# A graph attention layer on 8 cores: epilogue constants in one load, maxima ahead of the second spread, a new tail order

## The chip, the cores and the metric

The kernel runs on 8 cores of one Trainium2 chip. Each core computes 1024 of the 8192 output rows and needs nothing from the others while it runs. The metric is the device time of one execution in microseconds, that of the slowest core. Three runs were taken before the change.

## The reference

`x` is 8192x128 in float32, `adj` an 8192x8192 matrix of zeros and ones (int32) with ones on the diagonal; `D` is 128.

```python
Wh = x @ W_w.T
si = Wh @ a1
sj = Wh @ a2
e = si[:, None] + sj[None, :]
e = where(e >= 0, e, 0.2 * e)
alpha = softmax(where(adj == 0, -1e9, e), axis=1)
agg = alpha @ Wh
elu = where(agg > 0, agg, expm1(agg))
y = x + elu
mu, var = mean(y), mean((y - mu) ** 2)          # over the 128 columns
out = (y - mu) * rsqrt(var + 1e-5) * gamma + beta
```

## The kernel before, in words

A core takes its 1024 rows as the columns of a transposed adjacency: 64 tiles of 128 source rows by 1024 own rows, 512 KB each. For tile `t` VectorE makes the weights of all edges in one instruction (`weights`, L575): the larger of a row factor (in PSUM, `p_one` or `p_two`) and a column factor `g_cols`, limited by the adjacency's bits. TensorE then multiplies the 8 blocks of 128 own rows with the table of the tile (`product`, L287): the features of `x`, scaled by ScalarE (`scale_tile`, L437), and one column more for the softmax's denominator. A product in float32 is two passes, so a tile is 16 rows of the profile. The sums stay in PSUM (`acc`), four banks for the parts `PARTS` = blocks 0-2, 3-4, 5-6 and 7.

The scores come from `x` and the vectors a1 and a2 folded into W (`own_score`, `score` on VectorE). A running maximum of the column scores keeps the exponentials in range. There are three stages of tiles, 0-15, 16-39 and 40-63. Ahead of stage 1 and 2 the maximum is renewed: `part_max` on VectorE gives one value per partition, `column_max` on TensorE (L293) spreads their transposition over all partitions, `whole_max` on VectorE (L545) reduces it; `gaps`, `rises` on VectorE and `factors`, `p_half` on ScalarE make the new factors, and `rescale` scales what the sums hold. Each engine's program is written out in order, so these steps stand between tiles at fixed places: `MAX_AT` and `X_AT` say behind which tile VectorE puts a maximum and the scoring of a group of four tiles of `x`. At the start, TensorE spreads the row scores of the own rows in two halves (`spread`, L282), with products of zeros between (`warm`).

All loads are issued by SyncE, in the order that `loads_of` gives: `x` groups 0-3, the first adjacency tile, then adjacency with `x` groups between, the epilogue's constants ("tail", behind tile 40: W transposed, gamma and beta, the last two read by all 128 partitions from one row), and the last `ENDS` = 12 tiles in two column spans, blocks 0-4 (`b`, 320 KB) and blocks 5-7 (`c`, 192 KB). There are 20 buffers for adjacency and 12 slots for weights.

The end: TensorE takes tiles 52-57 for blocks 0-4 as they come, waits for all 12 (`pe.wait_ge(end_ready, ENDS)`), and finishes block by block over tiles 58-63 (`end_block`, 12 passes). Then, part by part: ScalarE copies the sums out of PSUM (`take_sums`, L444), TensorE transposes them (`turn`, L331), ScalarE copies these (`take_turned`, L451), TensorE multiplies by W (`project`, L343), ScalarE makes the exponential and the positive part (L459, L465), scaled by the reciprocal of the denominator from VectorE (`invert`), and VectorE adds, normalizes and scales (`add_exponential` L610 to `scale` L654), with GpSimd's power for the standard deviation (L719). The tiles of span `c` are multiplied in between. Four stores follow.

Of the kernel before, what the change touches and what calls it, by code (L numbers as in the profile page):

```python
# [14 lines left out]
P = 128  # L15
N = 8192
D = 128
# [23 lines left out]
X_AT = {0: 4, 2: 5, 4: 6, 6: 7, 8: 8, 10: 9, 14: 10, 18: 11, 22: 12, 26: 13, 30: 14, 34: 15}  # L41
# [3 lines left out]
def loads_of():  # L45

    order = [f"x{n}" for n in range(FIRST_GROUPS)] + ["a0"]
    for t in range(1, NT - ENDS):
        if t - 1 in X_AT:
            order.append(f"x{X_AT[t - 1]}")  # L50
        order.append(f"a{t}")
        if t == 40:
            order.append("tail")
# [18 lines left out]
def gat_kernel(nc, x_flat, adj_t, a_and_w, w_t, gamma, beta, out):  # L72

    ctx = ExitStack()
    with ctx:
# [19 lines left out]
        wt_sb = sb("wt_sb", [P, D])  # L95
        gamma_sb = sb("gamma_sb", [P, D])
        beta_sb = sb("beta_sb", [P, D])
# [26 lines left out]
        v_ps = p_two[:, 0:2 * D]  # L124

# [10 lines left out]
        tail_loaded = sem("tail_loaded")  # L136
        adj_loaded = [sem(f"adj_loaded{k}") for k in range(BUFS)]
# [80 lines left out]
        def _(sp):  # L218
# [19 lines left out]
            def load_tail():  # L238
                sp.dma_start(wt_sb[:, :], w_t).then_inc(tail_loaded, 16)
                sp.dma_start(gamma_sb[:, :], gamma.partition_broadcast(P)).then_inc(tail_loaded, 16)  # L240
                sp.dma_start(beta_sb[:, :], beta.partition_broadcast(P)).then_inc(tail_loaded, 16)
# [24 lines left out]
        def _(pe):  # L266
# [28 lines left out]

            def tile(t):
# [15 lines left out]
            def end_block(b):  # L312
                for t in range(NT - BY_BLOCK, NT):
                    mm = product(t, b)
                mm.then_inc(block_done, 1)
# [18 lines left out]
            def project(k):  # L334
# [3 lines left out]
                pe.wait_ge(tail_loaded, 16 * 3)  # L338
# [16 lines left out]
            spread(0)  # L355
            warm(2)
            spread(1)
            warm(2)
            column_max(0)
            warm(10)  # L360
            clear()
            for t in range(NT - ENDS):
                if t - 2 in MAX_AT:
                    column_max(MAX_AT[t - 2])
# [6 lines left out]
            for b in range(4):  # L371
                end_block(b)
            turn(0)
            end_block(4)
            project(0)
            for t in range(NT - ENDS, NT - BY_BLOCK):
                end_tile(t, 1)
                if t == NT - ENDS + 1:
                    turn(1)
                if t == NT - ENDS + 3:  # L380
# [4 lines left out]
            end_block(7)  # L385
            turn(2)
            turn(3)
# [4 lines left out]
        def _(act):  # L392
# [87 lines left out]
            for t in range(1, STAGES[0][1]):  # L480
                scale_tile(t)
            for s in (1, 2):
# [17 lines left out]
            take_sums(2)  # L500
# [276 lines left out]
```

## Time and profile before

| | us |
|---|---|
| Median of 3 runs | 158.3 |
| Range of the runs | 157.29 to 158.3 |
| The profiled execution | 158.32 |
| Its span, slowest core (core 7) | 156.5 |
| Its spans over the cores | 149.3 to 156.5 |

The span runs from the first to the last instruction of a core. In the profiled execution 1.82 us lie outside the slowest core's span. Times in the rows below are microseconds from the start of a core's span; PE is TensorE's products, PEld its weight loads, DVE is VectorE, ACT ScalarE, SP SyncE. On core 7 TensorE is busy for 134.2 us (86%), VectorE for 114.2 us (73%), ScalarE for 38.6 us (25%); 38.76 MB are moved, 248 GB/s on average.

### The profile page before, as it was taken

The page shows a single profiled execution, that of the slowest core. Times are in us where ns is not written, and L with a number is a line of the kernel's source. Part 1 is how long each engine was busy: PE and PEld are TensorE (multiplying, and loading weights), DVE is VectorE, ACT ScalarE, POOL GpSimd, SP SyncE. Part 2 cuts the span into 40 slices and gives each one's busy share as a digit, 9 for nine tenths or more (in the row PEclk, how much of TensorE's full clock was granted, in tenths as well). Part 3 has the DMA queues.
Part 4 walks back from the last instruction along what each step waited for, and adds up shares of the span by engine and source line. Part 5 has one row for each costly group of instructions (what it writes and reads, how often), then busy time and mean ns, then how long its engine had stood idle before and what let it go on. Part 6 is the DMA issues. An engine that isn't in the chain of part 4 may idle for free.

```text
span 156.5 us, 2929 instructions; the slowest of 8 cores (149.3 to 156.5 us)
## 1 busy us (share of the span) xinstructions
PE 134.2 (86%) x1103; PEld 127.9 (82%) x1103; DVE 114.2 (73%) x296; ACT 38.6 (25%) x126; POOL 4.0 (3%) x12
## 2 busy tenths in 40 slices
PE   5829899999989999999999996999999179999500
PEld 2615799999979999999999986999999179999400
DVE  0585899994999887968875918796687598061893
ACT  3015920000259900000000689100000000341520
POOL 2000000000000000000000000000000000011111
PEclk9995999999999999999999999999999956999955
DMA  6799999999999999999995499999999970000111
GB/s 99 214 303 327 311 327 315 326 341 330 351 312 302 316 320 352 342 314 320 327 338 162 109 308 324 372 309 197 286 316 310 270 282 33 0 0 4 50 34 50
DMA packets 14926, 38.76 MB, mean 248 GB/s; under 512 B 1600, under 2 KB 4672, under 8 KB 14912
## 3 DMA queue, kind: packets, MB, share of 16 engines
q1 hardware_dynamic: 14912, 38.58, 78.3%
q8 instruction: 9, 0.15, 0.3%
q14 instruction: 5, 0.04, 0.1%
HBM read 38.04 MB, written 0.52 MB: 246 GB/s over the span
## 4 chain that ended last, share of the span: by engine, by line
PE 52%; DMA 21%; DVE 16%; issue 5%; ACT 2%; POOL 1%; SPq 1%; POOLq 0%; DVEq 0%; ACTq 0%
PE acc L287 47%; DMA adj_sb<-adj_t 21%; DVE wgt L575 6%; DVE junk L529 3%; PE acc L275 2%; DVE agg L558 1%; DVE junk L517 1%; DVE work L654 1%; ACT work L459 1%; PE p_one L282 1%; PE p_two L343 1%; ACT p_one L396 1%; DVE stats L627 1%; DVE top L545 1%; PE p_two L351 1%
## 5 line engine op out<-in xcount | busy, mean ns | idle before, releaser
L287 PE MATMUL acc<-x_sb,wgt 128*128 128x129 f32 x896 | 105.9, 280 | 6.9 <-DVE wgt L575 6.7
L287 PEld LDWEIGHTS acc<-x_sb,wgt 128*128 128x128 f32 x896 | 103.9, 196 | 8.2 <-DVE wgt L575 7.8
L575 DVE SCALAR_TENSOR_TENSOR wgt<-p_one,g_cols,adj_sb 128x1024 f32<-128x1024 f32 (+3 forms) x53 | 52.4, 1020 | 11.9 <-DMA adj_sb<-adj_t 11.0
L575 DVE SCALAR_TENSOR_TENSOR wgt<-p_two,g_cols,adj_sb 128x1024 f32<-128x1024 f32 x24 | 30.3, 1281 | 5.1 <-DMA adj_sb<-adj_t 5.0
L437 ACT ACTIVATE x_sb<-x_sb,q_cols 128x128 f32<-128x128 f32 x56 | 16.9, 414 | 0.1
L287 PE MATMUL acc<-own_scaled,wgt 128*128 128x129 f32 x128 | 14.7, 276 | 0.6 <-DVE wgt L575 0.6
L287 PEld LDWEIGHTS acc<-own_scaled,wgt 128*128 128x128 f32 x128 | 14.5, 192 | 0.8 <-DVE wgt L575 0.8
L529 DVE CUSTOM_DVE_ANT_0 junk<-x_sb,work 128x128 f32<-128x128 f32 x64 | 14.6, 289 | 0.3 <-DVE wgt L575 0.3
L403 ACT ACTIVATE g_cols<-gap 128x24 f32<-128x24 f32 (+1 forms) x3 | 0.6, 215 | 49.3 <-DVE gap L550 49.3
L444 ACT COPY sums<-acc 128x258 f32<-128x258 f32 (+2 forms) x4 | 1.5, 375 | 41.0 <-PE acc L287 41.0
L275 PE MATMUL acc<-zeros 128*128 128x387 bf16 x25 | 7.9, 474 | 1.9 <-POOL zeros L727 1.9
L610 DVE SCALAR_TENSOR_TENSOR work<-work,x_sb 128x256 f32<-128x256 f32 (+2 forms) x4 | 1.7, 426 | 7.7 <-ACT work L459 7.7
L275 PEld LDWEIGHTS acc<-zeros 128*128 128x128 bf16 x25 | 3.4, 138 | 4.6 <-issue 2.6
L719 POOL TENSOR_TENSOR rstd<-var_eps,minus_half 128x2 f32<-128x2 f32 (+2 forms) x4 | 2.9, 716 | 149.4 <-DVE var_eps L638 149.4
L517 DVE CUSTOM_DVE_ANT_0 junk<-x_sb,work 128x128 f32<-128x128 f32 x8 | 1.8, 287 | 5.7 <-ACT work L469 5.7
L529 DVE DVE_READ_ACCUMULATOR2_ANT s_cols<- 128x1 f32 x64 | 5.5, 85 | 0.0
L282 PEld LDWEIGHTS p_one<-ident,si_cols 128*128 128x128 f32 x16 | 1.9, 189 | 4.3 <-DVE si_cols L517 4.3
L282 PE MATMUL p_one<-ident,si_cols 128*128 128x128 f32 x16 | 2.3, 288 | 3.5 <-DVE si_cols L517 3.5
L431 ACT ACTIVATE acc<-acc,shrink 128x129 f32<-128x129 f32 x16 | 4.3, 358 | 1.3 <-PE acc L287 1.3
L545 DVE TENSOR_REDUCE top<-p_two 128x1 f32<-128x128 f32 x2 | 0.6, 291 | 4.2 <-PE p_two L293 4.2
L396 ACT ACTIVATE p_one<-agg 128x512 f32<-128x512 f32 x4 | 2.4, 597 | 3.3 <-DVE agg L558 3.3
L558 DVE TENSOR_SCALAR agg<-si_sb,top 128x512 f32<-128x512 f32 x6 | 2.9, 482 | 0.0
(54 smaller groups left out, 44.7 us busy)
## 6 DMA issues: line engine op xcount, KB each, us to landing
adj_sb<-adj_t SPq DMA_DIRECT2D x52, 512.0 KB, 17.7
x_sb<-x_flat SPq DMA_DIRECT2D x16, 258.0 KB, 15.1
adj_sb<-adj_t SPq DMA_DIRECT2D x12, 320.0 KB, 17.4
adj_sb<-adj_t SPq DMA_DIRECT2D x12, 192.0 KB, 11.7
out<-work SPq DMA_DIRECT2D x2, 128.0 KB, 1.8
out<-work SPq DMA_DIRECT2D x1, 192.0 KB, 2.1
aw_sb<-a_and_w SPq DMA_DIRECT2D x1, 65.0 KB, 2.2
wt_sb<-w_t SPq DMA_DIRECT2D x1, 64.0 KB, 14.4
```

The costliest lines, as they stand in the source:

```text
L275: nc.tensor.matmul(acc[:, n % BANKS, 0:3 * DB], zeros[:, 0:P], zeros[:, :], start=True, stop=True, skip_group_check=True)
L282: mm = nc.tensor.matmul(p_one[:, b * P:(b + 1) * P], si_cols[:, b:b + 1].broadcast_to([P, P]), ident[:, :], start=True, stop=True)
L287: return nc.tensor.matmul(acc_of(b), wgt[:, t % SLOTS, b * P:(b + 1) * P], table_of(t), start=False, stop=t == NT - 1, skip_group_check=True)
L396: nc.scalar.activation((p_one, p_two)[s % 2][:, halves(h)], rise[:, halves(h)], ACT.Exp, scale=SLOPE - 1.0).then_inc(p_ready, 1)
L431: nc.scalar.activation(acc_of(b), acc_of(b), ACT.Copy, scale=shrink[:, s, b:b + 1]).then_inc(rescaled, 1)
L437: nc.scalar.activation(table_of(t)[:, 0:D], x_sb[:, t, 0:D], ACT.Copy, scale=q_cols[:, t:t + 1]).then_inc(scaled, 1)
L517: ins = nc.vector.tensor_tensor_reduce(junk[:, 2 + h, k, :], x_sb[:, b, 0:D], v1_row, 1.0, 0.0, ALU.mult, ALU.add, si_cols[:, b:b + 1])
L529: ins = nc.vector.tensor_tensor_reduce(junk[:, n % 2, k, :], x_sb[:, t, 0:D], v2_row, 1.0, 0.0, ALU.mult, ALU.add, s_cols[:, t:t + 1])
L545: nc.vector.reduce_max(top_of(s), max_ps_of(s), AX_X).then_inc(top_ready, 1)
L558: nc.vector.tensor_scalar(rise[:, halves(h)], si_sb[:, halves(h)], top_of(s), 0.0, ALU.add, ALU.max).then_inc(rise_ready, 1)
L575: return nc.vector.scalar_tensor_tensor(out=wgt[:, t % SLOTS, part], in0=(p_one, p_two)[s % 2][:, part], scalar=g_cols[:, t:t + 1], in1=ad ...
L719: nc.gpsimd.tensor_tensor(rstd[:, b0:b1], var_eps[:, b0:b1], minus_half[:, b0:b1], ALU.pow).then_inc(rstd_ready, 1)
```

## The change

- W transposed, gamma and beta come in one array of 128 rows of 130 floats, gamma and beta as columns, with one load behind tile 4. Ahead of tile 8 TensorE spreads the two columns over all partitions (`widen_rows`), and ScalarE copies them to SBUF at the end of stage 0's tables; VectorE waits for that copy instead of the loads.
- At the start TensorE does `column_max(0)` ahead of `spread(1)`. The products of zeros are 24 instead of 25: 6, 2 and 5 behind the first spread where 2, 2 and 10 stood.
- `column_max` of the later stages stands one tile earlier on TensorE. The first five groups of `x` that are loaded between tiles are loaded and scored one tile later.
- The tail: a transposition no longer follows a whole block but 8 of its 12 passes, the first projection stands inside block 4, and part 1's turn and projection follow tiles 52 and 53 of span `c` instead of 53 and 55. ScalarE makes part 1's exponentials ahead of the sums of part 2. VectorE inverts the denominators of the next part ahead of the statistics of the present one.

```diff
@@ -38,7 +38,7 @@
 XB = 4
 GROUPS = [(t, XB) for t in range(0, NT, XB)]
 FIRST_GROUPS = STAGES[0][1] // XB
-X_AT = {0: 4, 2: 5, 4: 6, 6: 7, 8: 8, 10: 9, 14: 10, 18: 11, 22: 12, 26: 13, 30: 14, 34: 15}
+X_AT = {1: 4, 3: 5, 5: 6, 7: 7, 9: 8, 10: 9, 14: 10, 18: 11, 22: 12, 26: 13, 30: 14, 34: 15}
 MAX_AT = {10: 1, 34: 2}
 
 
@@ -49,7 +49,7 @@
         if t - 1 in X_AT:
             order.append(f"x{X_AT[t - 1]}")
         order.append(f"a{t}")
-        if t == 40:
+        if t == 4:
             order.append("tail")
     for c in range(len(SPANS)):
         order += [f"{'bc'[c]}{t}" for t in range(NT - ENDS, NT)]
@@ -69,7 +69,7 @@
     return next(k for k, (b0, b1) in enumerate(PARTS) if b < b1)
 
 
-def gat_kernel(nc, x_flat, adj_t, a_and_w, w_t, gamma, beta, out):
+def gat_kernel(nc, x_flat, adj_t, a_and_w, w_t_and_rows, out):
 
     ctx = ExitStack()
     with ctx:
@@ -92,9 +92,8 @@
         num_t = sb("num_t", [P, OWN, D])
         si_sb = sb("si_sb", [P, ROWS])
         aw_sb = sb("aw_sb", [P, 2 + D])
-        wt_sb = sb("wt_sb", [P, D])
-        gamma_sb = sb("gamma_sb", [P, D])
-        beta_sb = sb("beta_sb", [P, D])
+        wgb_sb = sb("wgb_sb", [P, D + 2])
+        wide_sb = sb("wide_sb", [P, 2, D])
         ident = sb("ident", [P, P])
         zeros = sb("zeros", [P, 3 * DB], BF16)
         s_cols = sb("s_cols", [P, NT])
@@ -122,6 +121,9 @@
         rise = agg[:, :, :].rearrange("p b k -> p (b k)")
         v1_row, v2_row = (work[:, n, :] for n in range(2))
         v_ps = p_two[:, 0:2 * D]
+        wide_ps = p_two[:, 0:2 * D]
+        wt_sb = wgb_sb[:, 0:D]
+        gamma_sb, beta_sb = (wide_sb[:, n, :] for n in range(2))
 
         def max_ps_of(s):
 
@@ -134,6 +136,8 @@
         w_loaded = sem("w_loaded")
         x_loaded = [sem(f"x_loaded{n}") for n in range(len(GROUPS))]
         tail_loaded = sem("tail_loaded")
+        rows_wide = sem("rows_wide")
+        rows_ready = sem("rows_ready")
         adj_loaded = [sem(f"adj_loaded{k}") for k in range(BUFS)]
         late_loaded = [sem(f'late_loaded{k}') for k in range(ENDS)]
         consts_ready = sem("consts_ready")
@@ -236,9 +240,7 @@
                 sp.dma_start(adj_sb[:, t % BUFS, span(c)], adj_t[t, :, span(c)]).then_inc(end_sem(t, c), 16)
 
             def load_tail():
-                sp.dma_start(wt_sb[:, :], w_t).then_inc(tail_loaded, 16)
-                sp.dma_start(gamma_sb[:, :], gamma.partition_broadcast(P)).then_inc(tail_loaded, 16)
-                sp.dma_start(beta_sb[:, :], beta.partition_broadcast(P)).then_inc(tail_loaded, 16)
+                sp.dma_start(wgb_sb[:, :], w_t_and_rows).then_inc(tail_loaded, 16)
 
             def store(k):
                 b0, b1 = PARTS[k]
@@ -293,6 +295,15 @@
                 nc.tensor.matmul(max_ps_of(s), top[:, 2 * s:2 * s + 1].broadcast_to([P, P]), ident[:, :],
                                  start=True, stop=True).then_inc(max_done, 1)
 
+            def widen_rows():
+
+                pe.wait_ge(tail_loaded, 16)
+                for n in range(2):
+                    mm = nc.tensor.matmul(wide_ps[:, n * D:(n + 1) * D],
+                                          wgb_sb[:, D + n:D + n + 1].broadcast_to([P, P]), ident[:, :],
+                                          start=True, stop=True)
+                mm.then_inc(rows_wide, 1)
+
             def tile(t):
                 if t > 0:
                     pe.wait_ge(e_ready, t + 1)
@@ -309,10 +320,11 @@
                         mm.then_inc(part_used, 1)
                 mm.then_inc(used, 1)
 
-            def end_block(b):
-                for t in range(NT - BY_BLOCK, NT):
-                    mm = product(t, b)
-                mm.then_inc(block_done, 1)
+            def end_block(b, n0=0, n1=BY_BLOCK):
+                for n in range(n0, n1):
+                    mm = product(NT - BY_BLOCK + n, b)
+                if n1 == BY_BLOCK:
+                    mm.then_inc(block_done, 1)
 
             def end_tile(t, c):
 
@@ -335,7 +347,7 @@
                 b0, b1 = PARTS[k]
 
                 pe.wait_ge(num_t_ready, k + 1)
-                pe.wait_ge(tail_loaded, 16 * 3)
+                pe.wait_ge(tail_loaded, 16)
                 if k in (1, 3):
 
                     pe.wait_ge(pos_ready, PARTS[k // 2][1])
@@ -353,37 +365,43 @@
             mm.then_inc(v_done, 1)
             warm(4)
             spread(0)
+            warm(6)
+            column_max(0)
             warm(2)
             spread(1)
-            warm(2)
-            column_max(0)
-            warm(10)
+            warm(5)
             clear()
             for t in range(NT - ENDS):
-                if t - 2 in MAX_AT:
-                    column_max(MAX_AT[t - 2])
+                if t - 1 in MAX_AT:
+                    column_max(MAX_AT[t - 1])
+                if t == 8:
+                    widen_rows()
                 tile(t)
 
             pe.wait_ge(scaled, NT)
             for t in range(NT - ENDS, NT - BY_BLOCK):
                 end_tile(t, 0)
             pe.wait_ge(end_ready, ENDS)
-            for b in range(4):
+            for b in range(3):
                 end_block(b)
+            end_block(3, 0, 4)
             turn(0)
-            end_block(4)
+            end_block(3, 4, BY_BLOCK)
+            end_block(4, 0, 2)
             project(0)
+            end_block(4, 2, BY_BLOCK)
             for t in range(NT - ENDS, NT - BY_BLOCK):
                 end_tile(t, 1)
+                if t == NT - ENDS:
+                    turn(1)
                 if t == NT - ENDS + 1:
-                    turn(1)
-                if t == NT - ENDS + 3:
                     project(1)
             pe.wait_ge(end_ready, 2 * ENDS)
             end_block(5)
             end_block(6)
-            end_block(7)
+            end_block(7, 0, 4)
             turn(2)
+            end_block(7, 4, BY_BLOCK)
             turn(3)
             project(2)
             project(3)
@@ -479,6 +497,9 @@
             join(0)
             for t in range(1, STAGES[0][1]):
                 scale_tile(t)
+            act.wait_ge(rows_wide, 1)
+            nc.scalar.copy(wide_sb[:, :, :].rearrange("p n k -> p (n k)"), wide_ps).then_inc(rows_ready, 1)
+            act.wait_ge(rows_ready, 1)
             for s in (1, 2):
                 t0, t1 = STAGES[s]
                 factors(s)
@@ -497,9 +518,9 @@
             exponential(0)
             positive(0)
             take_turned(1)
-            take_sums(2)
             exponential(1)
             positive(1)
+            take_sums(2)
             take_sums(3)
             take_turned(2)
             take_turned(3)
@@ -695,18 +716,18 @@
                 for t in range(NT - ENDS, NT):
                     end_tile(t, c)
 
-            dve.wait_ge(tail_loaded, 16 * 3)
+            dve.wait_ge(rows_ready, 1)
             invert(0)
             for k in range(len(PARTS)):
                 add_exponential(k)
                 if k > 0:
                     scale(k - 1)
                 add_positive(k)
+                if k + 1 < len(PARTS):
+                    invert(k + 1)
                 statistics(k)
                 moments(k)
                 variance(k)
-                if k + 1 < len(PARTS):
-                    invert(k + 1)
                 centre(k)
             scale(len(PARTS) - 1)
 
@@ -738,10 +759,9 @@
     x_flat = given("x_flat", [NT * P * DB])
     adj_t = given("adj_t", [NT, P, ROWS], I32)
     a_and_w = given("a_and_w", [D, 2 + D])
-    w_t = given("w_t", [D, D])
-    gamma, beta = (given(name, [D]) for name in ("gamma", "beta"))
+    w_t_and_rows = given("w_t_and_rows", [D, D + 2])
     out = nc.dram_tensor("out", [ROWS, D], F32, kind="ExternalOutput").ap()
-    gat_kernel(nc, x_flat, adj_t, a_and_w, w_t, gamma, beta, out)
+    gat_kernel(nc, x_flat, adj_t, a_and_w, w_t_and_rows, out)
 
 
 def kernel(x, adj, L0_gnn_W_w, L0_gnn_a1, L0_gnn_a2, L0_gnn_gamma, L0_gnn_beta):
@@ -755,9 +775,8 @@
 
     shared = {
         "a_and_w": np.concatenate([np.stack([np.asarray(L0_gnn_a1), np.asarray(L0_gnn_a2)], axis=1), w], axis=1),
-        "w_t": np.ascontiguousarray(w.T),
-        "gamma": np.ascontiguousarray(L0_gnn_gamma),
-        "beta": np.ascontiguousarray(L0_gnn_beta),
+        "w_t_and_rows": np.concatenate(
+            [w.T, np.stack([np.asarray(L0_gnn_gamma), np.asarray(L0_gnn_beta)], axis=1)], axis=1),
     }
     maps = []
     for c in range(CORES):
```

## Rows read from the trace of the kernel before

**Rows 1.** All cores: span in us and mean granted clock; three of eight.

```profile
core 0: 149.4 us, clock 0.955
...
core 1: 155.0 us, clock 0.951
...
core 7: 156.5 us, clock 0.943
```

**Rows 2.** The chain that ended last, core 7: start, us, what; two pieces.

```profile
89.92 17.02 DMA adj_sb<-adj_t
...
109.14 16.06 DMA adj_sb<-adj_t
```

**Rows 3.** TensorE's timeline, cores 7, 1, 3, 5: products behind the last wait [idle before].

```profile
126.23 8.35 PE L287 MATMUL acc<-x_sb,wgt 128*128 128x129 f32 x48 [4.31 <-DVE wgt L575]
...
125.76 7.27 PE L287 MATMUL acc<-x_sb,wgt 128*128 128x129 f32 x48 [4.55 <-DVE wgt L575]
...
121.58 7.26 PE L287 MATMUL acc<-x_sb,wgt 128*128 128x129 f32 x48 [1.85 <-DVE wgt L575]
...
122.09 5.63 PE L287 MATMUL acc<-x_sb,wgt 128*128 128x129 f32 x48 [1.00 <-DVE wgt L575]
```

**Rows 4.** Stretches, cores 7, 7, 7, 1, 0; ends: clock, DMA share, GB/s.

```profile
82.00:92.00 10.00, 9.94 (x86) 9.53 (x85) 6.56 (x11) 4.50 (x16) 0.00 (x0) 1.00 0.58 171
92.00:104.00 12.00, 10.30 (x93) 10.11 (x92) 8.34 (x7) 6.55 (x23) 0.00 (x0) 1.00 1.00 343
...
125.20:131.90 6.70, 5.67 (x26) 5.67 (x27) 6.61 (x13) 0.00 (x0) 0.00 (x0) 0.50 0.50 186
...
82.00:92.00 10.00, 9.94 (x88) 9.68 (x87) 6.56 (x11) 3.30 (x11) 0.00 (x0) 1.00 0.55 175
...
82.00:92.00 10.00, 9.94 (x88) 9.68 (x87) 6.69 (x12) 3.30 (x11) 0.00 (x0) 1.00 0.88 273
```

**Rows 5.** Core 7, SyncE's timeline: the first adjacency issue behind the constants.

```profile
74.32 1.06 SPq L229 DMA_DIRECT2D adj_sb<-adj_t  x1
```

**Rows 6.** VectorE's timeline, core 7: first maximum, tiles 11-12, last maximum, tile 41.

```profile
13.09 0.29 DVE L545 TENSOR_REDUCE top<-p_two 128x1 f32<-128x128 f32 x1 [2.02 <-PE p_two L293]
...
34.57 2.58 DVE L575 SCALAR_TENSOR_TENSOR wgt<-p_one,g_cols,adj_sb 128x1024 f32<-128x1024 f32 x2
...
84.01 0.29 DVE L545 TENSOR_REDUCE top<-p_one 128x1 f32<-128x128 f32 x1 [2.65 <-PE p_one L293]
...
93.96 1.28 DVE L575 SCALAR_TENSOR_TENSOR wgt<-p_one,g_cols,adj_sb 128x1024 f32<-128x1024 f32 x1 [3.28 <-DMA adj_sb<-adj_t]
```

**Rows 7.** DMA issues, core 7: count, KB each, median us from issue to landing.

```profile
wt_sb<-w_t SPq DMA_DIRECT2D x1, 64.0 KB, 14.4
gamma_sb<-gamma SPq DMA_DIRECT2D x1, 64.0 KB, 16.4
beta_sb<-beta SPq DMA_DIRECT2D x1, 64.0 KB, 19.5
```

**Rows 8.** TensorE's timeline, core 7: tiles 1-7, tiles 8-11, the last spread of maxima.

```profile
19.17 12.78 PE L287 MATMUL acc<-own_scaled,wgt 128*128 128x129 f32 x112 [0.58 <-DVE wgt L575]
31.78 7.31 PE L287 MATMUL acc<-x_sb,wgt 128*128 128x129 f32 x64
...
83.58 0.39 PE L293 MATMUL p_one<-ident,top 128*128 128x128 f32 x2
```

**Rows 9.** ScalarE's timeline in the tail, core 7.

```profile
136.28 0.38 ACT L444 COPY sums<-acc 128x258 f32<-128x258 f32 x1 [0.86 <-PE acc L287]
...
136.96 0.88 ACT L459 ACTIVATE work<-p_two,rden 128x128 f32<-128x128 f32 x3 [0.29 <-PE p_two L343]
...
138.51 0.37 ACT L451 COPY num_t<-p_two 128x256 f32<-128x256 f32 x1
...
144.59 0.63 ACT L459 ACTIVATE work<-p_two,rden 128x128 f32<-128x128 f32 x2
...
148.11 0.63 ACT L459 ACTIVATE work<-p_one,rden 128x128 f32<-128x128 f32 x2 [1.50 <-DVE rden L604]
```

## The prediction

> **What bounds the kernel now.** I read the cores first: core 7 sets the time with 156.5 us, core 1 needs 155.0, core 0 only 149.4 [rows 1]. The same program on the same sizes differs by 7 us, so something that not every core pays equally lies on the path. The chain of waits of core 7 names it: before the last block of products it runs through two transfers of adjacency of 17.02 and 16.06 us [rows 2]. TensorE's own timeline then shows where the transfers hurt. It works without a pause for most of the span and stops once, ahead of the products of the last 12 tiles: 4.31 us on core 7, 4.55 on core 1, 1.85 on core 3, 1.00 on core 5 [rows 3]. The 48 products behind this stop take 8.35, 7.27, 7.26 and 5.63 us in the same order: where TensorE stood for 1.85 us or more the granted clock is 0.50, the 1.2 GHz level, for a while [rows 3, 4].
>
> Why does the adjacency come late? The DMA rate by stretches: on core 7 it is 343 GB/s after 92 us, but 171 GB/s from 82 to 92 us, with the DMA engines busy 0.58 of that time. Core 1 shows 175, core 0 273 [rows 4]. Nothing is short of issues there: the adjacency tile behind the hole was issued at 74.32 us [rows 5], and VectorE still waits 3.28 us for it, until 93.96 [rows 6]. What stands ahead of it in the queue are the three loads of the epilogue, 64 KB each, which land 14.4, 16.4 and 19.5 us after their issue [rows 7]. Two of them read the same 512 bytes 128 times. So the hole is the price of those loads: 10 x (1 - 171/343) = 5.0 us of lost transfer on core 7, 4.9 on core 1, 2.0 on core 0, and their own 196 KB at 343 GB/s add 0.57 everywhere.
>
> **The change, part by part.**
>
> *One load for three, early.* It takes out 5.0 + 0.57 = 5.6 us of DMA time on core 7, 5.5 on core 1, 2.6 on core 0. It adds one load of 128 rows of 520 B behind tile 4. No row shows that load in a full queue, so I bound it: below by its bytes, 66.6 KB at 343 GB/s = 0.2 us; above by a third of the hole of core 7, 1.86 us. I take 0.5, near the lower end, because reads of the same 512 B, the odd thing about two of the three, are gone. A gain below 0.2 is excluded, since the bytes must move. Net for the arrival of the last wide tiles: -5.1 us on core 7, -5.0 on core 1, -2.1 on core 0. On SyncE's queue one issue is added among the first tiles and three go from about 70 us on; issues run more than 14 us ahead of landings [rows 7], which hides both.
>
> The Trainium skill, page "DMA: Bandwidth & Descriptors", section "How a descriptor splits into AXI transactions", says that a row which doesn't begin on 256 B fetches what lies ahead of it as well. Rows 520 B apart mostly don't; by that a row costs up to 24 beats for 16, an estimate from that page, and the upper bound of 1.86 us would be 2.8 and the end 0.9 us later. No run before shows it.
>
> *Spreading by PE.* Four passes on TensorE ahead of tile 8, one copy on ScalarE. The nearest row: two passes of this shape, for a maximum, take 0.39 us [rows 8], so four at most 0.8, on TensorE at a place where it is not what ends last (below). ScalarE's copy of 128x256 is nearest to the sums' copy of 128x258, 0.38 us [rows 9], and lies between the first and the second stage's table rows, where ScalarE waits for VectorE. Cover gone, they cost 1.2 us together. The new wait of TensorE for the load holds everything behind tile 8; that is about 30 us, and even a load as slow as the slowest of the three (19.5 us from issue [rows 7], issued at 9) is there by 28.5.
>
> *Start.* The maxima's transposition now stands ahead of the second row-score spread, so VectorE's wait of 2.02 us at 13.09 [rows 6] goes; next in line is ScalarE's copy of the second half, which moves the first weights by about 1.0 us. The first scoring, four reductions on VectorE, moves from behind tile 0 to behind tile 1. Together with five warming products fewer after the spread, tile 1, which TensorE starts at 19.17 [rows 8], could start about 2.2 us earlier. This doesn't last: by tile 11, whose weights VectorE begins at 34.57 and ends at 35.85 [rows 6], the lead is 1.3 us: TensorE's 64 passes of tiles 8 to 11 run from 31.78 [rows 8], so the last 16 begin at about 37.1. And VectorE lives on arriving tiles there, half a microsecond later than before because of the new load. I count 0.4 to 1.3 us for TensorE.
>
> *Maxima one tile earlier.* VectorE's wait of 2.65 us at 84.01 [rows 6], and the one like it at the change of stage before, shrink by a tile, 1.8 us. TensorE gains a few tenths at each change of stage.
>
> So TensorE would come to the last wait of the main loop at about 118.9 instead of 121.9 us on core 7: 1.7 us that it stood for the hole itself, 1.0 from the start, 0.3 from the maxima. The tiles come at 126.23 - 5.1 = 121.1. **The transfers still end last**: the gains of start and maxima are worth nothing at the end, and TensorE waits some 2.2 us. That is above the 1.85 us after which core 3's clock fell, so I keep a fall of the clock, in the shape of core 1: 7.27 us for 48 products, 1.1 less than core 7 had.
>
> *New order of the tail.* Against it: the projection of part 1 now follows 12 products after its sums are complete, and ScalarE does the exponentials and positive parts of part 0 before it hands out the turned sums of part 1. By the rows: sums copied from 136.28, exponentials from 136.96, turned sums at 138.51 and 0.37 long [rows 9]. In the new order the exponentials begin 0.27 us after the sums (the projection is already there), the turned sums are out 0.27 + 1.55 + 0.37 = 2.2 us after the sums' copy begins, or 2.4 after block 4 ends; TensorE gets there after two rounds of 6 products (0.70 each, from 48 in 5.63 [rows 3]) and a turn of 0.22, 1.6 us. It waits 0.8 to 0.9 us, with 60 products queued behind. For it: part 1's exponentials no longer stand behind the sums of part 2 (ScalarE begins them at 144.59, behind these sums), and the exponentials of part 2 no longer wait 1.50 us for VectorE's reciprocals [rows 9]: next is the projection itself, at about 147.1 instead of 148.11. The rest is VectorE work in a row, and GpSimd's power of part 2 takes back a quarter: -0.8. Sum of the tail: +0.1.
>
> **Sum.** Core 7: 156.5 - 5.1 - 1.1 + 0.1 = 150.4. Core 1: 155.0 - 5.0 + 0.1 = 150.1. Core 0 would fall to about 147.5. The profiled execution took 158.32 us, 1.82 more than its span and equal to the median of 158.3. Forecast: 150.4 + 1.8 = **152.2 us**.
>
> **Rivals.**
>
> 1. The clock doesn't fall, because the wait gets shorter than on core 3 (1.85 us) and nearer to core 5 (1.00): 7.27 - 5.63 = 1.6 less, 150.6 us. For it: 2.2 us is close to the edge. Chance 0.20.
>
> 2. The new load is dear, 1.86 us, and the wait ahead of the second projection lets the clock fall a second time (1.6): 152.2 + 1.4 + 1.6 = 155.2 at most. For it: ScalarE's order; against it: core 5 stood 1.00 us without harm. Chance 0.19.
>
> 3. Every 64 KB load costs about the same, 2.6/3 = 0.87 us as on core 0, and the rest of the hole of cores 1 and 7 has another cause, which stays. Then 2 x 0.87 = 1.7 us go, the long wait and its slow clock stay, and the time is 158.3 - 1.7 + 0.1 = 156.7. Against it: the hole opens and closes with these three loads on every core whose stretch I read. Chance 0.06. The Trainium skill, page "DMA: Bandwidth & Descriptors", section "Measured (HBM→SBUF, 128 partitions, SWDGE, issued from GpSimd)", gives 0.95 us for 64 KB; by that two loads fewer are 1.9 us and the time 156.5. Core 0's 0.87 agrees, the 1.86 of core 7 does not.
>
> 4. Slower than before: the hole moves to the front with the load. Place: the DMA queue behind tile 4, where VectorE has only a few tiles in hand. If the one load takes as long as all three did, 5.6 us, the last wide tiles come when they came before, and nothing is won; from there every microsecond counts fully, and at 8 us TensorE's stop begins 2.4 us later: 158.3 + 2.4 + 0.1 = 160.8. For it only that no row shows the load at this place; against it that its rows lie apart. Chance 0.03.
>
> **How the numbers follow.** Forecast 0.50, rivals 0.20, 0.19, 0.06, 0.03, and 0.02 for no change by causes unnamed. The low end is rival 1 with the load at 0.2 and no wait in the tail: 150.6 - 0.3 - 0.9 = 149.4. The high end is rival 2, 155.2, given as 155.4. The range leaves out rivals 3 and 4 and holds about 0.87 of the cases. One per cent, 1.6 us, is about what a measurement of this kernel can tell from no change. Faster by more than that are the forecast, rivals 1 and 2 and half of rival 3: 0.92; within it the other half and the unnamed causes: 0.05; slower 0.03.
>
> **What would show it.** The DMA rate of 82 to 92 us should be near 340 GB/s on all cores, and the cores' spans should lie closer together. A dip after tile 4, at about 20 us, prices the new load. VectorE's wait ahead of tile 41 should be gone. TensorE's stop before the last 12 tiles should be near 2 us and the granted clock behind it 0.50 for some microseconds; full clock there is rival 1. In the tail TensorE should stand about 0.9 us ahead of the second projection, and VectorE's first addition of part 2 should come 3.5 instead of 4.5 us after the sums of part 2 are taken. I am wrong if the rate between 82 and 92 us stays low without the three loads, if the stop at the last wait is as long as now, or if TensorE starves from tile 5 on.

## The result, and the profile after

The changed kernel takes 150.69 us (median of 4 runs, 148.8 to 152.25) beside 158.05 for the kernel before (157.29 to 158.3): ratio 0.950 [0.941, 0.960], some 7.4 us less. The forecast was 152.2, in a range of 149.4 to 155.4. The profiled execution is the longest of the four: 152.25 us, 1.75 more than its span of 150.5. It lies 2.3% above the fastest of them and counts as a slow run, so the ratio is that of the other three.

The cores of the profiled execution (span, mean granted clock), of which four stand here:

```profile
core 0: 146.7 us, clock 0.980
core 1: 149.2 us, clock 0.975
core 2: 150.5 us, clock 0.972
...
core 7: 147.6 us, clock 0.987
```

They answer to [rows 1]. The cores lay between 149.3 and 156.5 us and now lie between 146.2 and 150.5; core 7, which set the time, no longer does. Where it gained, the stretches show; the last three columns are the granted clock, the DMA share and GB/s. Cores 7, 1 and 0 of the changed kernel, in this order:

```profile
16.00:24.00 8.00, 7.73 (x67) 7.36 (x66) 7.96 (x26) 3.32 (x12) 0.00 (x0) 1.00 0.97 317
82.00:92.00 10.00, 10.00 (x90) 9.86 (x90) 9.31 (x14) 6.17 (x22) 0.00 (x0) 1.00 1.01 317
...
104.00:112.00 8.00, 8.00 (x74) 8.00 (x74) 6.49 (x7) 0.00 (x0) 0.00 (x0) 1.00 0.99 311
...
82.00:92.00 10.00, 10.00 (x90) 9.86 (x89) 9.49 (x13) 6.65 (x24) 0.00 (x0) 1.00 1.01 332
...
82.00:92.00 10.00, 10.00 (x90) 9.85 (x89) 9.50 (x12) 6.46 (x22) 0.00 (x0) 1.00 1.01 335
104.00:112.00 8.00, 8.00 (x74) 8.00 (x73) 5.58 (x7) 0.00 (x0) 0.00 (x0) 1.00 0.97 306
```

The hole of 171, 175 and 273 GB/s [rows 4] is filled: the eight cores move 304 to 335 GB/s there, a little under the 340 that I had named. Of VectorE's wait of 3.28 us [rows 6], waits of 0.35 to 0.66 us are left between 88 and 98 us on core 7. Between 16 and 24 us, where the new load now travels, no new hole opens: 317 to 326 GB/s on the eight cores. One stretch I had not read before I predicted, 104 to 112 us, belongs here as well. In the kernel before, on core 7:

```profile
104.00:112.00 8.00, 8.00 (x74) 8.00 (x73) 5.69 (x5) 0.00 (x0) 0.00 (x0) 1.00 0.96 234
```

234 GB/s there became 311; on core 0, 263 became 306.

Next come TensorE's rows at the last wait of the main loop and in the tail. First the passes behind that wait on cores 7, 1, 5 and 2, then on cores 1 and 2 the second projection and the 56 passes behind it:

```profile
119.76 5.18 PE L289 MATMUL acc<-x_sb,wgt 128*128 128x129 f32 x44 [1.47 <-DVE wgt L596]
...
119.83 6.82 PE L289 MATMUL acc<-x_sb,wgt 128*128 128x129 f32 x44 [2.03 <-DVE wgt L596]
...
119.52 6.82 PE L289 MATMUL acc<-x_sb,wgt 128*128 128x129 f32 x44 [2.53 <-DVE wgt L596]
...
119.53 5.18 PE L289 MATMUL acc<-x_sb,wgt 128*128 128x129 f32 x44 [1.47 <-DVE wgt L596]
...
131.72 0.71 PE L355 MATMUL p_two<-wgb_sb,num_t 128*128 128x128 f32 x4 [0.71 <-ACT num_t L469]
132.27 6.42 PE L289 MATMUL acc<-x_sb,wgt 128*128 128x129 f32 x56
...
131.39 0.82 PE L355 MATMUL p_two<-wgb_sb,num_t 128*128 128x128 f32 x4 [2.32 <-ACT num_t L469]
132.01 7.99 PE L289 MATMUL acc<-x_sb,wgt 128*128 128x129 f32 x56
```

The stop of core 7 is 1.47 us instead of 4.31 [rows 3] and ends at 119.76 instead of 126.23. The 44 passes behind it (before, the 48 that the prediction calls products, since a transposition now stands four passes earlier) take 5.18 us on cores whose clock holds, 6.82 on cores 1 and 5. On core 2 the clock holds here and falls later, behind a wait of 2.32 us ahead of the second projection: its 56 passes take 7.99 us, core 1's 6.42. Core 2 sets the time of this execution. No other trace shows a fall at this place: core 6 of the changed kernel's second profile, further down, waits 1.64 us there and keeps its clock. The stretches say the same of the clock; core 1 behind the last wait, then core 2 behind the second projection:

```profile
121.00:125.00 4.00, 4.00 (x23) 4.00 (x23) 3.81 (x8) 0.00 (x0) 0.00 (x0) 0.57 0.36 130
...
131.90:135.40 3.50, 3.50 (x19) 3.50 (x19) 3.25 (x16) 1.14 (x4) 0.90 (x1) 0.52 0.00 0
```

Why core 2 waits stands on VectorE and ScalarE. These are rows of VectorE's timeline of core 2, then of core 1: the last six or ten weights, and the reciprocals.

```profile
125.80 3.24 DVE L596 SCALAR_TENSOR_TENSOR wgt<-p_one,g_cols,adj_sb 128x384 f32<-128x384 f32 x6 [1.04 <-DMA adj_sb<-adj_t]
...
129.15 0.17 DVE L625 RECIPROCAL rden<-den 128x3 f32<-128x3 f32 x1
...
121.57 5.34 DVE L596 SCALAR_TENSOR_TENSOR wgt<-p_one,g_cols,adj_sb 128x384 f32<-128x384 f32 x10 [0.19 <-issue]
...
127.02 0.18 DVE L625 RECIPROCAL rden<-den 128x3 f32<-128x3 f32 x1
```

ScalarE's timeline of core 2:

```profile
129.42 0.88 ACT L477 ACTIVATE work<-p_two,rden 128x128 f32<-128x128 f32 x3 [1.52 <-DVE rden L625]
...
130.93 0.41 ACT L469 COPY num_t<-p_two 128x256 f32<-128x256 f32 x1
...
139.14 0.37 ACT L462 COPY sums<-acc 128x258 f32<-128x258 f32 x1 [5.75 <-PE acc L289]
```

The transfers of span `c` came late on core 2, VectorE takes the reciprocals of part 0 behind their weights, and ScalarE's exponentials, for which the turned sums of part 1 now wait, start 1.52 us late. On core 1 the reciprocals are there in time.

### The profile page after: what moved, and what is told of

It is laid out like the page before. It is cut to its first block, busy times and chain, and to the rows that moved or that the text cites. A ratio compares the mean times of both kernels' runs of the same rounds, so it can differ in the third digit from the quotient of the medians.

```text
span 150.5 us, 2935 instructions; the slowest of 8 cores (146.2 to 150.5 us)
## 1 busy us (share of the span) xinstructions
PE 132.4 (88%) x1106; PEld 126.6 (84%) x1106; DVE 114.5 (76%) x296; ACT 39.0 (26%) x127; POOL 4.1 (3%) x12
## 4 chain that ended last, share of the span: by engine, by line
DMA 35%; PE 31%; SPq 15%; DVE 10%; issue 4%; ACT 2%; POOL 0%; POOLq 0%; DVEq 0%; ACTq 0%
DMA adj_sb<-adj_t 35%; PE acc L289 30%; DVE wgt L596 7%; SPq L233 6%; SPq L226 5%; SPq L240 4%; ACT work L477 1%; DVE junk L550 1%; DVE work L675 1%; PE p_two L355 1%; ACT agg L483 1%; POOL rstd L740 0%; SPq L243 0%; DVE agg L579 0%; PE p_one L355 0%
## 5 line engine op out<-in xcount | busy, mean ns | idle before, releaser
L289 PE MATMUL acc<-x_sb,wgt 128*128 128x129 f32 x896 | 104.3, 278 | 2.1 <-DVE wgt L596 2.1
L289 PEld LDWEIGHTS acc<-x_sb,wgt 128*128 128x128 f32 x896 | 102.8, 194 | 3.0 <-DVE wgt L596 2.6
L289 PE MATMUL acc<-own_scaled,wgt 128*128 128x129 f32 x128 | 15.3, 278 | 1.0 <-DVE wgt L596 1.0
L277 PE MATMUL acc<-zeros 128*128 128x387 bf16 x24 | 6.2, 399 | 1.9 <-POOL zeros L748 1.9
L277 PEld LDWEIGHTS acc<-zeros 128*128 128x128 bf16 x24 | 2.7, 117 | 3.7 <-POOL zeros L748 1.9
L355 PE MATMUL p_two<-wgb_sb,num_t 128*128 128x128 f32 x12 | 2.0, 293 | 2.3 <-ACT num_t L469 2.3
L622 DVE TENSOR_SCALAR den<-sums 128x2 f32<-128x2 f32 (+2 forms) x4 | 0.6, 160 | 4.4 <-ACT sums L462 4.4
L355 PEld LDWEIGHTS p_two<-wgb_sb,num_t 128*128 128x128 f32 x12 | 1.6, 192 | 2.5 <-ACT num_t L469 2.5
```

Of the source, the lines that this page charges most:

```text
L277: nc.tensor.matmul(acc[:, n % BANKS, 0:3 * DB], zeros[:, 0:P], zeros[:, :], start=True, stop=True, skip_group_check=True)
L289: return nc.tensor.matmul(acc_of(b), wgt[:, t % SLOTS, b * P:(b + 1) * P], table_of(t), start=False, stop=t == NT - 1, skip_group_check=True)
L355: mm = nc.tensor.matmul(blocks_of(k, proj_ps[k])[:, b - b0, :], num_t[:, b, :], wt_sb[:, :], start=True, stop=True)
```

## The experiments

Each ratio is to the kernel before, timed on the same chip in the same series of runs; the kernel before took 158.12 us beside the first four, 159.68 beside the next four, 157.24 beside the last three.

**The kernel before, gamma and beta lying 128 times in memory.** Nothing else differs: three loads of the same size at the same place.

```diff
-                sp.dma_start(gamma_sb[:, :], gamma.partition_broadcast(P)).then_inc(tail_loaded, 16)
-                sp.dma_start(beta_sb[:, :], beta.partition_broadcast(P)).then_inc(tail_loaded, 16)
+                sp.dma_start(gamma_sb[:, :], gamma).then_inc(tail_loaded, 16)
+                sp.dma_start(beta_sb[:, :], beta).then_inc(tail_loaded, 16)
```

> The kernel before, but gamma and beta lie 128 times in memory, so the three loads behind tile 40 keep their place, number, rows of 512 B and bytes, and no row is read twice. If reads of the same 512 B made the hole: 320 to 345 GB/s in 82 to 92 us on all cores, VectorE's wait ahead of tile 41 gone, last wide tiles about 4.5 us earlier on the cores that waited most, 152 to 154 us. If loads of short rows cost that anywhere: the rate stays at 170 to 275 GB/s and the time at 157 to 158.5.

150.70 us, ratio 0.9535 [0.9504, 0.9567]. The stretches of core 7:

```profile
82.00:92.00 10.00, 9.95 (x88) 9.68 (x87) 6.97 (x13) 3.58 (x12) 0.00 (x0) 1.00 0.98 306
104.00:112.00 8.00, 8.00 (x74) 8.00 (x73) 5.17 (x6) 0.00 (x0) 0.00 (x0) 1.00 0.99 293
```

TensorE's timeline around the last wait, cores 0 and 1:

```profile
120.69 5.63 PE L287 MATMUL acc<-x_sb,wgt 128*128 128x129 f32 x48 [0.55 <-DVE wgt L575]
...
115.73 10.77 PE L287 MATMUL acc<-x_sb,wgt 128*128 128x129 f32 x95
```

The hole is filled on all eight cores (303 to 315 GB/s, where I had put 320 to 345 on record), the stretch from 104 to 112 us is higher too, and the stop is gone on every core but core 0, where 0.55 us are left; TensorE is the bound to the end, and the time is below the 152 to 154 us on record. So the hole was the two loads whose 128 partitions read one 512-byte row, not the bytes and not the number of loads. Within the intervals this edit alone gives the whole gain of the change.

**One load and the spread, front and tail as before.** From the changed kernel, `X_AT`, the order at the start, the place of the maxima and the tail are put back:

```diff
-X_AT = {1: 4, 3: 5, 5: 6, 7: 7, 9: 8, 10: 9, ...}
+X_AT = {0: 4, 2: 5, 4: 6, 6: 7, 8: 8, 10: 9, ...}
...
-            warm(6)
-            column_max(0)
             warm(2)
             spread(1)
-            warm(5)
+            warm(2)
+            column_max(0)
+            warm(10)
...
-                if t - 1 in MAX_AT:
-                    column_max(MAX_AT[t - 1])
+                if t - 2 in MAX_AT:
+                    column_max(MAX_AT[t - 2])
```

> Only the one load behind tile 4 with its spread by TensorE and ScalarE's copy; start, scoring, maxima and tail as before. If the transfers alone set the end, as forecast: 149 to 152 us, equal to the changed kernel within 1 us; TensorE, which starts 2 us later, stops less long ahead of the last 12 tiles (under 1.5 us). If start and maxima count at the end: 152.5 to 154.

150.95 us, 0.9544 [0.9513, 0.9575], and again no stop of TensorE ahead of the last 12 tiles. With the experiment above as its neighbour it prices the new load, since their fronts are the same: between 16 and 24 us the cores 0, 1 and 7 move 322, 318 and 308 GB/s with it and 329, 334 and 334 without it, which is 0.2, 0.4 and 0.6 us of transfer (0.3 on the mean of the eight cores, 317 against 329), and its own 0.2 comes on top.

**The changed kernel with the three old loads behind tile 4**, and no spread:

```diff
-                sp.dma_start(wgb_sb[:, :], w_t_and_rows).then_inc(tail_loaded, 16)
+                sp.dma_start(wt_sb, w_t).then_inc(tail_loaded, 16)
+                sp.dma_start(gamma_sb, gamma.partition_broadcast(P)).then_inc(tail_loaded, 16)
+                sp.dma_start(beta_sb, beta.partition_broadcast(P)).then_inc(tail_loaded, 16)
```

> The changed kernel with the three loads of before behind tile 4 instead of the one, and no spread by TensorE. If the hole goes with the loads: a dip to below 250 GB/s somewhere between 16 and 32 us, VectorE waiting several us for tiles 5 to 8, the last wide tiles 2 to 6 us later than in the changed kernel, 153 to 158 us. If the place made the hole: no dip, 150 to 151.5 us.

155.68 us, 0.9843 [0.9812, 0.9875]: 5 us slower than with the one load (150.69). Its stretches on core 1 and, for the first of them, on core 0:

```profile
16.00:24.00 8.00, 7.73 (x67) 7.36 (x67) 6.57 (x22) 3.29 (x12) 0.00 (x0) 1.00 0.90 154
82.00:92.00 10.00, 10.00 (x92) 10.00 (x91) 8.68 (x19) 0.94 (x3) 0.00 (x0) 1.00 1.02 337
...
16.00:24.00 8.00, 7.73 (x67) 7.36 (x66) 7.75 (x23) 3.31 (x12) 0.00 (x0) 1.00 0.92 273
```

and VectorE on core 1:

```profile
27.61 1.28 DVE L584 SCALAR_TENSOR_TENSOR wgt<-p_one,g_cols,adj_sb 128x1024 f32<-128x1024 f32 x1 [5.00 <-DMA adj_sb<-adj_t]
```

The hole goes where the loads go, and is about as deep there: 154 on core 1, 273 on core 0. It is rival 4's mechanism, and the changed kernel escapes it because its load has a row for each partition.

**The changed kernel with the old tail:**

```diff
-            for b in range(3):
+            for b in range(4):
                 end_block(b)
-            end_block(3, 0, 4)
             turn(0)
-            end_block(3, 4, BY_BLOCK)
-            end_block(4, 0, 2)
+            end_block(4)
             project(0)
-            end_block(4, 2, BY_BLOCK)
...
-                if t == NT - ENDS:
-                    turn(1)
                 if t == NT - ENDS + 1:
+                    turn(1)
+                if t == NT - ENDS + 3:
                     project(1)
...
+            take_sums(2)
             exponential(1)
             positive(1)
-            take_sums(2)
```

(and VectorE's reciprocals behind the variance again).

> The changed kernel with the order of the tail of before on TensorE, ScalarE and VectorE. By the forecast's sum (a wait of 0.9 us ahead of the second projection against 0.8 us won behind the last product) the two are equal: 150 to 151.5 us. If the wait ahead of the projection also lets the clock fall, as on the slowest core of the changed kernel's profile (2.32 us there), the old order is 1 to 2 us faster in its slow cores: 149 to 150. If the wait costs nothing: 151.5 to 152.5.

150.57 us, 0.9498 [0.9454, 0.9541], against 0.950 [0.941, 0.960] for the change itself: the new order of the tail is worth nothing that these runs can tell, which leaves about 1% either way. TensorE at the last wait, cores 3 and 6:

```profile
120.63 5.62 PE L289 MATMUL acc<-x_sb,wgt 128*128 128x129 f32 x48 [1.58 <-DVE wgt L592]
...
119.73 7.25 PE L289 MATMUL acc<-x_sb,wgt 128*128 128x129 f32 x48 [2.54 <-DVE wgt L592]
```

**The changed kernel again**, as the base of the next three, unedited.

> The changed kernel once more, beside the three that follow. 149 to 152 us, with the slowest core one on which the granted clock fell to 0.50 behind a wait of TensorE: ahead of the last 12 tiles (over about 1.9 us) or ahead of the second projection (over 0.7 us). If the spread of its runs has another cause, the slowest core shows full clock from 17 us to the end of the products.

152.69 us, 0.9565 [0.9531, 0.9599]. The time is above the range on record, in a series in which the kernel before is longer too. Cores 2 and 5:

```profile
121.70 5.18 PE L289 MATMUL acc<-x_sb,wgt 128*128 128x129 f32 x44 [2.27 <-DVE wgt L596]
...
120.90 6.74 PE L289 MATMUL acc<-x_sb,wgt 128*128 128x129 f32 x44 [2.23 <-DVE wgt L596]
```

Core 5, with the shorter of the two stops, loses its clock and sets the time (150.2 us of span), as expected; core 2 keeps it.

**The second projection three tiles and more later, the first reciprocals ahead of the last six weights:**

```diff
-                if t == NT - ENDS + 1:
+                if t == NT - ENDS + 5:
                     project(1)
...
                 for t in range(NT - ENDS, NT):
+                    if c == 1 and t == NT - BY_BLOCK:
+                        invert(0)
                     end_tile(t, c)
```

> The changed kernel with part 1's projection behind tile 57 of span c instead of 53, and VectorE's first reciprocals ahead of its last six weights of span c. If the wait ahead of that projection is a loss of 0.7 to 2.3 us on TensorE, as the trace of the changed kernel shows, it goes on all cores and the last products end 0.7 us earlier or more: spans of 145.5 to 148.5 us, the time 0.7 to 1.5 us under the changed kernel. If the wait is made up later by shorter ones (as the forecast's sum had it, plus 0.1): equal within 0.4 us.

151.85 us, 0.9502 [0.9477, 0.9527]. The wait ahead of the second projection is gone on every core, and the clock still falls on three of eight behind the last wait, which now set the time. Cores 4 and 3:

```profile
121.41 6.82 PE L289 MATMUL acc<-x_sb,wgt 128*128 128x129 f32 x44 [1.87 <-DVE wgt L596]
...
120.83 5.18 PE L289 MATMUL acc<-x_sb,wgt 128*128 128x129 f32 x44 [2.12 <-DVE wgt L596]
```

**Eight products of zeros ahead of the last wait**, into a tile that nobody reads then:

```diff
+WARM_LAST = 8
...
+            for n in range(WARM_LAST):
+                nc.tensor.matmul(p_two[:, 0:3 * DB], zeros[:, 0:P], zeros[:, :], start=True, stop=True,
+                                 skip_group_check=True)
             pe.wait_ge(end_ready, ENDS)
```

> The changed kernel with eight products of zeros more, into PSUM that nobody reads, between TensorE's last tile of span b that comes singly and its wait for all 12: 1.3 us of work inside a stop of 0.8 to 2.5 us. If the fall of the clock behind that stop sets the slowest core: the 44 products behind it take 5.2 us on every core, and the time is 1 to 1.6 us under the changed kernel, or less where the second wait lets the clock fall. If not: equal, or up to 0.5 us slower, as on the cores with the shortest stop.

151.6 us, 0.9489 [0.9462, 0.9516]. Core 1:

```profile
118.87 1.48 PE L386 MATMUL p_two<-zeros 128*128 128x387 bf16 x8
120.18 5.08 PE L290 MATMUL acc<-x_sb,wgt 128*128 128x129 f32 x44
...
130.72 0.71 PE L356 MATMUL p_two<-wgb_sb,num_t 128*128 128x128 f32 x4 [1.10 <-ACT num_t L473]
```

The 44 passes take 5.08 to 5.18 us on all eight cores; the wait ahead of the second projection stays (0.70 to 1.32 us).

**Both edits together**, timed beside the three above and again beside the two below.

> Both: the late projection with early reciprocals, and the eight products of zeros. If the two waits and the clock behind them are what is left: full clock from 17 us to the last product on all cores, spans of 145 to 146.5 us, 147 to 148.5 us in all, and less spread between runs. If the arrival of the last wide tiles alone is left: 149 to 150.5.

150.54 us, 0.9418 [0.9383, 0.9452]. The granted clock is 1.00 from 18 us to the last product on all eight cores, and of the two waits only 0.64 us on core 1, behind the zeros, are left. The ratio is the lowest of this series, but the time is at the upper end of the 149 to 150.5 us on record for a kernel in which the arrival of the last wide tiles is left, and not in 147 to 148.5; the kernel before took 159.68 us beside it.

> The late projection, the early reciprocals and the eight products of zeros once more, beside the two above: ratio to the kernel before 0.938 to 0.946, as in its first run.

148.12 us (147.93 to 148.93), 0.9430 [0.9404, 0.9455]. This version beats both kernels, the changed one by the ratios of the series before (0.9418 against 0.9565). Its core 7:

```profile
80.39 37.72 PE L290 MATMUL acc<-x_sb,wgt 128*128 128x129 f32 x332
117.95 1.48 PE L386 MATMUL p_two<-zeros 128*128 128x387 bf16 x8
119.44 5.18 PE L290 MATMUL acc<-x_sb,wgt 128*128 128x129 f32 x44
```

**The old front with the late projection**, no zeros at the end: the front edits of the second experiment on top of the late projection.

> One load behind tile 4, the tail with the late projection and the early reciprocals, but start, scoring and maxima as before, and no extra products of zeros. TensorE should come to its wait for the last 12 tiles at about 120.5 us instead of 118, with a stop under 1 us and full clock behind it. If the earlier start is worth nothing because the transfers end last: within 0.7 us of the same kernel with the new front and eight products of zeros (e9). If start and maxima are worth their 2 us at the end: 1.5 to 2.5 us slower than that.

150.12 us, 0.9549 [0.9525, 0.9573]. Core 7:

```profile
84.74 41.06 PE L289 MATMUL acc<-x_sb,wgt 128*128 128x129 f32 x360
```

TensorE never stops here, it only arrives later, and its clock is 1.00 on all cores, so that zeros have no stop to fill. Beside the version with both edits, in the same series, the old front costs 2.0 us: the front's gain is real, and hidden in the changed kernel by what is late next.

**The kernel before with one of the two broadcasts left:**

```diff
-                sp.dma_start(beta_sb[:, :], beta.partition_broadcast(P)).then_inc(tail_loaded, 16)
+                sp.dma_start(beta_sb[:, :], beta).then_inc(tail_loaded, 16)
```

> The kernel before with beta lying 128 times in memory and gamma still read by 128 partitions from one row. If each such read costs its part of the hole: the rate in 82 to 92 us lies between, near 250 GB/s on the cores that had 175, the stop ahead of the last 12 tiles is about 2 us, and the time 153 to 155.5 us. If one alone makes the whole hole (two only queue behind each other): 157 to 158.5. If one is free: 150.5 to 151.5.

152.48 us, 0.9688 [0.9659, 0.9717]. Core 1's stretch, and in a second fence its TensorE:

```profile
82.00:92.00 10.00, 9.94 (x87) 9.57 (x85) 7.21 (x12) 4.01 (x14) 0.00 (x0) 1.00 0.97 254
```

```profile
121.49 5.63 PE L287 MATMUL acc<-x_sb,wgt 128*128 128x129 f32 x48 [1.05 <-DVE wgt L575]
```

254 GB/s lies between 175 with two broadcasts and 312 with none, and on the mean of the eight cores 268 lies between 222 and 311: each has its share, about half. Single cores scatter from 221 to 333. The time came lower than I had put on record: TensorE arrives so late with the old front that stops of 0.34 to 1.78 us are left on five cores and none on three, and no clock is lost behind them.

## Why the prediction was right, and where it was not

**The cause of the hole** was right, and the first experiment shows it. It also confirms which loads: not all three, but the two that broadcast. Rival 3 (every load costs the same) falls with the same run: with three loads of separate rows the stretch from 82 to 92 us moves 306 GB/s on core 7 and 312 on core 1. The Trainium skill, page "DMA: Bandwidth & Descriptors", section "Measured (HBM→SBUF, 128 partitions, SWDGE, issued from GpSimd)", gives 0.95 us for 64 KB, by which three would cost 2.9 us. The trace is cheaper: beside the changed kernel, which moves 317 and 332 there, 10 x (1 - 306/317) = 0.35 and 10 x (1 - 312/332) = 0.6 us are lost, with 0.57 for the bytes 0.9 to 1.2 us for the three. This is an estimate: the changed kernel's own cores differ by as much in that stretch (304 to 335 GB/s).

**The size of the hole** is the first term that was mis-sized: -5.1 us forecast for core 7's last wide tiles, -6.5 measured (126.23 to 119.76); -5.0 and -5.9 on core 1. The bytes were right and the rate was not. By the forecast 1.75 MB come late (5.1 us at 343 GB/s). Core 7 moved 1.81 MB in the 6.5 us between the start of the last wide tile's weights in the changed kernel (118.80) and in the kernel before (125.30), but at 279 GB/s, as the first row shows. The other two are the stretch from the hole up to there, before and after:

```profile
118.80:125.30 6.50, 3.11 (x28) 2.92 (x27) 4.43 (x7) 0.00 (x0) 0.00 (x0) 0.98 0.97 279
...
82.00:118.80 36.80, 35.04 (x308) 34.44 (x307) 25.67 (x28) 11.06 (x38) 0.00 (x0) 1.00 0.88 268
...
82.00:118.80 36.80, 36.28 (x323) 35.95 (x322) 30.04 (x34) 11.05 (x38) 0.00 (x0) 1.00 0.98 312
```

That is 9.86 against 11.48 MB, 1.62 MB short, of which the hole makes 10 x (317 - 171) = 1.46 MB. The second dip takes another 8 x (311 - 234) = 0.62 MB, but the stretches beside it give 0.47 MB back (343 against 322 GB/s from 92 to 104 us, 320 against 293 from 112 to 120). Why the rate is low there I can't say: at a DMA share of 0.96 issues were not short. The three old loads moved to the front leave 271 to 275 GB/s from 104 to 112 us on cores 0, 1 and 7, and without any broadcast the first experiment has 278 to 294 on the eight cores from 112 to 120. It stays open.

**The new load at 0.5 us** held: 0.4 to 0.8 by the second experiment, 0.5 on the mean of the cores. The bound of 1.86 us was not reached. The rule on unaligned rows that I had set against it (the Trainium skill, page "DMA: Bandwidth & Descriptors", section "How a descriptor splits into AXI transactions") would have added its 0.9 us only at that bound. What part of the 0.2 to 0.6 us beyond the bytes is alignment no run here tells apart. The spread by TensorE took 0.61 us against the 0.8 I allowed and held nothing up: ScalarE stood 11.26 us for it on core 7, but its next step, at 37.71 us, stood another 6.76 for VectorE.

**Start and maxima.** Tile 1 starts at 17.07 us on core 7 (19.17 before [rows 8]; 17.0 expected), and TensorE reaches the last wait there at 118.3 where I had 118.9. "Worth nothing at the end" holds for the changed kernel, where the transfers end last, within what the second and fourth experiments, old and new front with the old tail, can tell (0.9544 against 0.9498, overlapping intervals). As a property of the edit it is wrong: with the waits behind it removed the same front is worth 2.0 us.

**The stop and the clock** is the step that failed. "Above the 1.85 us after which core 3's clock fell" made one core's stop into a bound. Core 7's stop was 1.47 instead of 2.2 us and its clock held, so its 44 passes took 5.18 us. For 48 passes full speed saves 8.35 - 5.63 = 2.7 us where I had allowed 1.1. That is rival 1's case on this core. That the median of 150.69 meets rival 1's 150.6 is partly luck: by that number core 7's span would be 148.8 us, and it is 147.6, while in the trace the longest cores are others, on which the clock did fall. Nor is there one bound: stops of 2.12, 2.19 and 2.27 us kept the clock, stops of 1.87, 1.95 and 2.03 lost it. Which core falls changes from run to run, and a fall costs about 1.6 us (6.82 - 5.18).

**The tail** was right in sum and wrong in one wait. The wait ahead of the second projection is 0.70 to 0.86 us on six cores, as forecast. I took VectorE's reciprocals to be in time; on core 0 they are 0.42 us late for ScalarE, and the wait is 1.24, on core 2 they are 1.52 late, and it is 2.32, with a slow clock behind it worth 7.99 - 6.42 = 1.57. This is rival 2's second fall, without its dear load, and on this core of this trace alone. The gain was as forecast: core 2's sums of part 2 are taken at 139.14 us, and VectorE's first addition of that part is this row of its timeline,

```profile
142.70 0.42 DVE L631 SCALAR_TENSOR_TENSOR work<-work,x_sb 128x256 f32<-128x256 f32 x1 [1.47 <-ACT work L477]
```

3.56 us later, for 3.5 expected. With the old tail the time is the same within about 1%.

**The sum.** Core 7: -6.5 for the arrival, -2.7 for the clock, and the rest of its -8.9 (156.5 to 147.6) is +0.3 in the tail; forecast -5.1, -1.1, +0.1. Two terms were too small by 1.4 and 1.6 us on the core I had followed, and with 0.2 more in the tail its span is 2.8 us below the 150.4 that I forecast for it. The profiled execution still comes within 0.1 us of the forecast, but by chance: it is core 2's second fall of the clock that brings it there, and the median of the four runs lies 1.5 us lower.

## What to carry to other kernels

A small load that reads one row for all partitions can hold up the whole queue: give each partition its own row, or load a column and spread it on chip. When a hole in the transfer rate is priced, count the bytes that are missing and price them at the rate of the stretch in which they come in the end, and look for what a later stretch gives back. When the transfers came earlier here, the next late things were a stop of a microsecond or two and the clock behind it; filling the stop with products nobody needs, and moving the second projection behind products that don't wait for it, gave 1.5% more (ratio 0.9565 to 0.9418, on one chip).

## What the runs showed of the hardware

- Reading 64 KB as 128 times one row of 512 bytes, in the stretch from 82 to 92 us: the eight cores move 171 to 273 GB/s with two such loads (222 on the mean), 221 to 333 with one (268), 303 to 315 with none (311). On core 1 that is 10 x (1 - 175/312) = 4.4 us of transfer for two and 1.9 for one, on core 0 1.25 and 0.8.
- Neighbouring cores don't pay alike. In the trace of the kernel before, one of cores 0 and 1, 2 and 3, 4 and 5, 6 and 7 moves 171 to 175 GB/s in that stretch and the other 269 to 273. In the 34 executions of it whose spans are on record, the two differ by 2.9 us or more in 130 of 136 pairs, and it is now the one, now the other that is longer. With the rows lying apart no pair differs by more than 1.4 us. What decides between the two was not tried.
- The granted clock doesn't follow the length of a stop alone: it fell behind 1.87 us on one core and not behind 2.27 on another, in runs of the same code up to that point. In these traces no stop of up to 1.83 us at one of the two places lost the clock, and every one of 2.32 us and more did. Eight products of zeros in the stop kept it on all cores.
